# Attention scores in halves: even and odd heads in turn into two banks, the second half ahead of the FFN's gate and upward products

## The chip, the cores and the metric

The kernel runs on the 8 cores of one Trainium2 chip. Each core takes one of the eight sequences (512 tokens of 128 features) and runs the same program on it; the cores exchange nothing. The time is that of the device, in microseconds, of the slowest core. Three runs of the kernel before gave 1069.29, 1069.96 and 1071.73 us; their median is 1069.96.

A core has TensorE (matrix products, into PSUM banks of 128 partitions x 512 fp32), VectorE, ScalarE, GpSimd and SyncE (which only starts DMAs here). In the profile they are PE (PEld for its weight loads), DVE, ACT, POOL and SP. Each engine works through its own instructions in the order in which the program lists them; semaphores join the engines.

## The reference

Three parts follow each other for each sequence:

```
# 1. memory filter: x @ W1 + b, a causal band of 40 taps, @ W2 + b; residual and layernorm
# 2. six layers, each:
q, k, v = split(x_shifted @ Wqkv)              # 16 heads of 64
q = rotary(l2norm(q) * q_scale); k = rotary(l2norm(k) * k_scale)
sim = q k^T * 8 over windows of 32 tokens (own window and the one before), masked
out = softmax(sim) v ;  x = x + out @ Wo
h = x_shifted; h = layernorm(h); a, gate = split(h @ W1 + b1)
x = x + (a * gelu(gate)) @ W2 + b2
# 3. two recurrent layers and a gate over 512 tokens in order, then a mixture of 8 experts
```

Only part 2 has to do with the change. The scores `sim` of a block of 128 tokens are computed head by head as a 128 x 128 product over 64 features, onto a mask.

## The kernel before, in words

`stage_layers` treats six layers x four blocks of 128 tokens as 24 items. It runs a software pipeline of 28 steps. In step s the projections of item s are made, the scores of item s-1, the values (probabilities times v) of item s-2 and the output product and FFN of item s-3; a few pieces are one step later still. Each engine has one long list for a step, written out by hand (TensorE from L707, ScalarE from L856, GpSimd from L947, VectorE from L1178). The lists are the only order there is: an engine whose next instruction waits does nothing else.

**Scores.** `scores(s, q)` (L592) makes a quarter q = 0..3, that is four heads, in one bank, `bankS[q % 2]`. Quarters 0 and 2 are even heads (features in partitions 0 to 63), 1 and 3 odd heads (partitions 64 to 127). First the mask is written by an identity product (L605), then the four heads are added (L608; each fp32 product shows as two records of 64 rows x 128 columns). For all but a layer's first block a strip of 32 queries against the last window of the block before follows (L613 and L617). A quarter may start when the exponentials two quarters back have read its bank.

**Softmax.** VectorE takes the maximum of each head of the quarter (`maximum`, L1077), multiplies it with the key's norm factor (`offset`, L1088), ScalarE makes the four exponentials with their sums (`exponentials`, L796), VectorE inverts the sums (`invert`, L1096), and VectorE (quarters 0 and 1) or GpSimd (2 and 3) multiplies (`normalise`, L481).

**Transposes.** q, k (`turn_qk`) and the probabilities (`turn_p`) are transposed on TensorE (L571) into two banks in turn, in the fixed sequence GROUPS (L464); ScalarE copies each result out (`copy_qk` L775, `copy_p` L784). `turn(n)` waits until all groups up to n-2 are copied: `turn_p(3)` waits for `copy_qk(3)`.

**Values and output.** `values` (L638, L639) puts eight heads into bankO, alternating between column halves; ScalarE copies it (`copy_o`, L807); `output` (L652) waits for both halves' copies.

**FFN.** `gates` (L682) and `ups` (L694), gelu on ScalarE (L850), `hidden` on VectorE (L1154, three products), `ffn_output` (L704) at the head of TensorE's next step, and the residual sum `ended` on VectorE (L1163), followed by `rotate(s, 3)`.

**Old order around the change.** On TensorE: quarter 0, projection 2, quarter 1, variance, turn of k, first half of values, turn_p(2), spread, turn_p(3), projection 3, turn of q, gates, ups, quarter 2; next step: FFN output, v projection, second half of values, v projection, quarter 3, output product. On ScalarE: exponentials 0 before `copy_qk(3)`, exponentials 1 before `copy_o(1)`, exponentials 2 behind `copy_o(1)` and `copy_qk(0)`, exponentials 3 behind `copy_qk(2)`. SyncE only loads weights and copies two strips of v per item (L523, L524) once VectorE has written v.

## Time and profile before

| | us |
|---|---|
| median of three runs | 1069.96 |
| the profiled execution, device time | 1072.86 |
| its span (first to last instruction, slowest core, core 5) | 1071.0 |
| spans of the eight cores | 1065.7 to 1071.0 |
| busy in the span: PE / DVE / ACT / POOL | 919.5 / 863.6 / 670.6 / 434.2 |
| mean granted TensorE clock, by core | 0.791 to 0.800 |

The device time holds 1.9 us beside the span. The page's second part cuts the span into 40 slices of 26.8 us: the layers fill slices 4 to 25, the recurrence (where TensorE has one-column products and a half clock) the rest. Busy shares over the whole span mix these stages, and the chain that ended last is followed back only through the recurrence; what a change in the layers is worth is read from windows and instructions within them. A matmul's duration in a row includes its way through the array; how long TensorE is taken up is the distance to the next start.

### The profile page before, as it was taken

To read this page: it belongs to the slowest core of one execution; us is meant where nothing else is said; L and a number is where in the kernel's file an instruction comes from. 1 tells how busy PE (TensorE), PEld (TensorE's weight loads), DVE (VectorE), ACT (ScalarE), POOL (GpSimd) and SP (SyncE) were. 2 spreads that over 40 slices of the span, in tenths; PEclk is the share of its full clock that TensorE was granted. 3 is DMA by queue.
4 is the path that set the end of the run, shared out by engine and by line. 5 is a ranking of instruction groups with operands and counts; after the bars stand their busy time and mean duration, and the time that the engine had idled before them with its cause. 6 is when DMAs were issued, how large, how long until landed. Compare 5 with 4: busy or idle time off the path is not lost. (4 is left out here: it accounts for less than half of the span.)

```text
span 1071.0 us, 37844 instructions; the slowest of 8 cores (1065.7 to 1071.0 us)
## 1 busy us (share of the span) xinstructions
PE 919.5 (86%) x14714; PEld 735.7 (69%) x14714; DVE 863.6 (81%) x3554; ACT 670.6 (63%) x2474; POOL 434.2 (41%) x366
## 2 busy tenths in 40 slices
PE   7388999999999999999999886678878877778686
PEld 3156878878887887888788675566666666666563
DVE  7288888787788878787888722799999999999765
ACT  0136878877888888788888653455455455555433
POOL 0268677766766766677767602100000000000112
PEclk9669999989999999899999979655555555555589
DMA  3202011110201121020102000100000000000000
GB/s 107 70 10 75 21 53 28 60 53 12 76 11 54 23 73 52 12 75 12 53 14 78 11 1 1 29 5 4 3 5 4 4 4 5 4 4 5 3 0 10
DMA packets 16546, 30.10 MB, mean 28 GB/s; under 512 B 4056, under 2 KB 7408, under 8 KB 16368
## 3 DMA queue, kind: packets, MB, share of 16 engines
q1 hardware_dynamic: 16368, 27.68, 9.1%
q8 instruction: 117, 1.92, 0.7%
q14 instruction: 61, 0.50, 0.2%
HBM read 21.12 MB, written 0.26 MB: 20 GB/s over the span
## 5 line engine op out<-in xcount | busy, mean ns | idle before, releaser
L1754 DVE TENSOR_SCALAR sb_rec_scaled_w<-sb_keep_lru_w,sb_rec_state 128x128 f32<-128x128 f32 x1024 | 246.5, 281 | 1.6
L796 ACT ACTIVATE sb_lay_prob<-ps_lay_bankS,sb_lay_nmax,sb_lay_rn 128x128 f32<-128x128 f32 x384 | 171.6, 468 | 2.9 <-DVE sb_lay_nmax L1088 2.4
L541 PE MATMUL ps_lay_bankA<-sb_keep_wqkv,sb_lay_xs 128*128 128x512 f32 x432 | 143.0, 442 | 26.6 <-DVE sb_keep_wqkv L990 14.8
L912 POOL TENSOR_TENSOR sb_lay_rn<-sb_lay_floor,sb_keep_power 128x8 f32<-128x8 f32 x96 | 158.0, 1646 | 6.9 <-DVE sb_lay_floor L1068 4.5
L1800 DVE TENSOR_TENSOR_SCAN sb_rec_state<-sb_rec_factor,sb_rec_state 128x2 f32<-128x2 f32 x1024 | 143.7, 160 | 12.3 <-ACT sb_rec_factor L1660 4.4
L920 POOL TENSOR_TENSOR sb_lay_rot<-sb_lay_rot,sb_lay_rotb 128x512 f32<-128x512 f32 x96 | 123.4, 1286 | 31.7 <-DVE sb_lay_rotb L1036 31.7
L608 PE MATMUL ps_lay_bankS<-sb_lay_kT,sb_lay_qT 64*128 64x128 f32 x768 | 114.8, 291 | 0.0
L608 PEld LDWEIGHTS ps_lay_bankS<-sb_lay_kT,sb_lay_qT 64*128 64x128 f32 x768 | 96.0, 193 | 27.2 <-issue 27.2
L759 ACT ACTIVATE sb_lay_sq<-ps_lay_bankA 128x512 f32<-128x512 f32 x96 | 58.3, 608 | 73.5 <-PE ps_lay_bankA L541 73.5
L481 POOL TENSOR_TENSOR sb_lay_prob<-sb_lay_prob,sb_lay_rsum 128x512 f32<-128x512 f32 x48 | 50.4, 1050 | 132.5 <-DVE sb_lay_rsum L1096 132.5
L541 PEld LDWEIGHTS ps_lay_bankA<-sb_keep_wqkv,sb_lay_xs 128*128 128x128 f32 x432 | 74.5, 200 | 40.3 <-issue 15.1
L1447 PE MATMUL ps_keep_a0even<-sb_rec_factor,sb_rec_scaled_w 128*32 128x1 f32 x2040 | 72.5, 201 | 29.5 <-ACT sb_rec_factor L1660 6.4
L1447 PE MATMUL ps_keep_a0odd<-sb_rec_factor,sb_rec_scaled_w 128*32 128x1 f32 x2048 | 73.0, 202 | 26.1 <-DVE sb_rec_scaled_w L1754 4.8
L1660 ACT ACTIVATE sb_rec_factor<-ps_keep_a0even 128x1 f32<-128x1 f32 x256 | 43.8, 171 | 74.3 <-PE ps_keep_a0even L1447 74.2
L1660 ACT ACTIVATE sb_rec_factor<-ps_keep_a0odd 128x1 f32<-128x1 f32 x256 | 43.8, 171 | 71.3 <-PE ps_keep_a0odd L1447 71.1
L1447 PEld LDWEIGHTS ps_keep_a0even<-sb_rec_factor,sb_rec_scaled_w 128*32 128x32 f32 x2040 | 51.5, 140 | 52.1 <-DVE sb_rec_scaled_w L1754 30.8
L1447 PEld LDWEIGHTS ps_keep_a0odd<-sb_rec_factor,sb_rec_scaled_w 128*32 128x32 f32 x2048 | 52.0, 141 | 48.4 <-DVE sb_rec_scaled_w L1754 33.3
L796 ACT ACTIVATION_READ_ACCUMULATOR sb_lay_prob<-ps_lay_bankS,sb_lay_nmax,sb_lay_rn 128x1 f32 x384 | 82.0, 214 | 0.0
L1077 DVE TENSOR_REDUCE sb_lay_smax<-ps_lay_bankS 128x4 f32<-128x512 f32 x96 | 65.1, 678 | 19.6 <-PE ps_lay_bankS L617 15.7
L1447 PE MATMUL ps_rec_a1odd<-sb_rec_factor,sb_rec_scaled_w 128*32 128x1 f32 x2048 | 72.3, 200 | 4.7 <-ACT sb_rec_factor L1660 4.4
L1447 PE MATMUL ps_rec_a1even<-sb_rec_factor,sb_rec_scaled_w 128*32 128x1 f32 x2040 | 72.1, 201 | 0.9 <-ACT sb_rec_factor L1660 0.5
L1730 POOL TENSOR_TENSOR sb_rec_base<-sb_keep_x,sb_keep_xn 128x256 f32<-128x256 f32 x2 | 1.7, 837 | 175.1 <-DVE sb_rec_state L1800 175.1
(348 smaller groups left out, 2231.7 us busy)
## 6 DMA issues: line engine op xcount, KB each, us to landing
sb_keep_wraw<-att_wqkv SPq DMA_DIRECT2D x36, 256.0 KB, 6.7
sb_lay_vmix<-sb_lay_vtok SPq DMA_DIRECT2D x48, 128.0 KB, 2.3
sb_lay_wo<-att_wo SPq DMA_DIRECT2D x6, 512.0 KB, 4.8
sb_lay_w<-ffn_w SPq DMA_DIRECT2D x6, 384.0 KB, 5.1
sb_keep_wraw<-moe_w SPq DMA_DIRECT2D x6, 256.0 KB, 4.5
sb_lay_w<-ffn_w SPq DMA_DIRECT2D x6, 192.0 KB, 4.9
sb_lay_scale<-att_scale SPq DMA_DIRECT2D x6, 128.0 KB, 5.9
sb_keep_lru_w<-lru_w SPq DMA_DIRECT2D x1, 576.0 KB, 7.5
```

The source lines that it names most:

```text
L481: eng.tensor_tensor(prob[:, heads, :], prob[:, heads, :], rsum[:, heads].unsqueeze(2).broadcast_to([P, HQ, P]), ALU.mult).then_inc(done, 1)
L541: last = pe.matmul(bank[:, :], xs[a][:, i % 2, :], wqkv[c][:, j, :], start=(n == 0), stop=(n == 2))
L608: last = pe.matmul(bank[:, k * P:(k + 1) * P], qT[rows, pair, :], kT[rows, pair, i % 2, :], start=False, stop=k == HQ - 1 and u == 0, skip ...
L759: act.activation(sq[:, j % 2, :], bankA[j % 2][:, :], ACT.Square).then_inc(sq_done, 1)
L796: last = act.activation(prob[:, place, :], bankS[q % 2][:, k * P:(k + 1) * P], ACT.Exp, bias=nmax[:, place:place + 1], scale=rn[:, i % 2, ...
L912: pool.tensor_tensor(rn[:, i % 2, j, :], floor[:, i % 2, j, :], keep["power"][:, 0:1].broadcast_to([P, HB]), ALU.pow).then_inc(rn_done, 1)
L920: pool.tensor_tensor(rot[:, i % 2, j, :], rot[:, i % 2, j, :], rotb[:, j % 2, :], ALU.add).then_inc(added, 1)
L1077: dve.tensor_reduce(smax[:, heads], bankS[q % 2][:, :].rearrange("p (h e) -> p h e", e=P), AX.X, ALU.max, negate=True).then_inc(smax_done, 1)
L1447: last = pe.matmul(out[m:m + COLS, :], weights[:, m:m + COLS], src, start=start, stop=stop, skip_group_check=True)
L1660: act.activation(factor[n][:, 1, t:t + 1], column(n, t), ACT.Sigmoid, scale=-1.0).then_inc(kept_scaled[n], 1)
L1754: dve.tensor_scalar(scaled_w[n][:, t % 2, :], w[:, W_HF[n], :], v[n][:, t:t + 1], None, ALU.mult).then_inc(kept_scaled[n], 1)
L1800: dve.tensor_tensor_scan(state[n][:, BEFORE:TO, t + 1], factor[n][:, :, t], state[n][:, V:TO + 1, t], 0.0, ALU.mult, ALU.add).then_inc(v_d ...
```

## The change

- `bankS` is one tensor of two banks. `scores(s, g)` makes a half (g = 0, 1: eight heads) in place of two quarters: both masks, then the heads of the half with even and odd in turn, then both mask strips, then the strips' heads in turn. It waits for both quarters of exponentials of the half before.
- On TensorE half 0 stands where quarter 0 was. Half 1 stands behind projection 3, ahead of the turn of q, gates and ups. Nothing stands where quarters 1, 2 and 3 were.
- `maximum`, `offset` and `invert` treat a half at once. On VectorE the maximum and offset of half 0 stand where maximum 0 was; those of half 1 open the next step; invert 0 stands before the hidden products, invert 1 before rotate(s, 0).
- ScalarE makes exponentials 0 and 1 before `copy_qk(3)`, 2 before `copy_o(1)`, 3 behind `copy_qk(0)`.
- GpSimd's `normalise(2)` stands behind add(0), next to `normalise(3)`, in place of the end of the step.

```
@@ -413,3 +413,3 @@
         bankT = keep["a0"]
-        bankS = [f.ps(f"bankS{i}", [P, BANK]) for i in range(2)]
+        bankS = f.ps("bankS", [P, 2, BANK])
         bankO = f.ps("bankO", [P, BANK])
@@ -479,3 +479,3 @@
             heads = slice(q * HQ, (q + 1) * HQ)
-            eng.wait_ge(rsum_done, i * NQ + q + 1)
+            eng.wait_ge(rsum_done, i * 2 + q // 2 + 1)
             eng.tensor_tensor(prob[:, heads, :], prob[:, heads, :], rsum[:, heads].unsqueeze(2).broadcast_to([P, HQ, P]),
@@ -591,3 +591,3 @@
 
-            def scores(s, q, lag=LAG_S):
+            def scores(s, g, lag=LAG_S):
                 i = item(s, lag)
@@ -597,14 +597,16 @@
 
-                for j in (0, 2) if q < 2 else (1, 3):
+                for j in (g, 2 + g):
                     pe.wait_ge(t_out, group("t", j, i) + 1)
-                need(pe, exp_done, i * NQ + q - 1)
+                need(pe, exp_done, i * NQ + 2 * g)
                 if i == 0:
                     pe.wait_ge(keep["const_in"], 32)
-                bank = bankS[q % 2]
-                rows = slice(q % 2 * DH, (q % 2 + 1) * DH)
-                pe.matmul(bank[:, :], keep["ident16"][:, :], keep["mask"][:, min(u, 1), :], start=True, stop=False, skip_group_check=True)
+                rows = [slice(par * DH, (par + 1) * DH) for par in range(2)]
+                for par in range(2):
+                    pe.matmul(bankS[:, par, :], keep["ident16"][:, :], keep["mask"][:, min(u, 1), :], start=True, stop=False,
+                              skip_group_check=True)
                 for k in range(HQ):
-                    pair = q // 2 * HQ + k
-                    last = pe.matmul(bank[:, k * P:(k + 1) * P], qT[rows, pair, :], kT[rows, pair, i % 2, :], start=False,
-                                     stop=k == HQ - 1 and u == 0, skip_group_check=True)
+                    for par in range(2):
+                        last = pe.matmul(bankS[:, par, k * P:(k + 1) * P], qT[rows[par], g * HQ + k, :],
+                                         kT[rows[par], g * HQ + k, i % 2, :], start=False, stop=k == HQ - 1 and u == 0,
+                                         skip_group_check=True)
                 if u:
@@ -612,8 +614,10 @@
                     last_slots = lambda heads: heads.rearrange("p (k n) -> p k n", n=P)[:, :, LAST:P]
-                    pe.matmul(last_slots(bank[0:WIN, :]), keep["ident16"][:, 0:WIN], last_slots(keep["mask"][:, 1, :]), start=True,
-                              stop=False, skip_group_check=True)
+                    for par in range(2):
+                        pe.matmul(last_slots(bankS[0:WIN, par, :]), keep["ident16"][:, 0:WIN], last_slots(keep["mask"][:, 1, :]),
+                                  start=True, stop=False, skip_group_check=True)
                     for k in range(HQ):
-                        pair = q // 2 * HQ + k
-                        last = pe.matmul(bank[0:WIN, k * P + LAST:(k + 1) * P], qT[rows, pair, 0:WIN], kT[rows, pair, (i - 1) % 2, LAST:P],
-                                         start=False, stop=k == HQ - 1, skip_group_check=True)
+                        for par in range(2):
+                            last = pe.matmul(bankS[0:WIN, par, k * P + LAST:(k + 1) * P], qT[rows[par], g * HQ + k, 0:WIN],
+                                             kT[rows[par], g * HQ + k, (i - 1) % 2, LAST:P], start=False, stop=k == HQ - 1,
+                                             skip_group_check=True)
                 last.then_inc(s_ps, 1)
@@ -712,3 +716,2 @@
                 project_v(s, 1, lag=1)
-                scores(s, 3, lag=LAG_S + 1)
                 if u is not None:
@@ -730,3 +733,2 @@
                 project_qk(s, 2)
-                scores(s, 1)
                 if u is not None:
@@ -742,2 +744,3 @@
                 project_qk(s, 3)
+                scores(s, 1)
                 turn_qk(s, 0, lag=LAG_S - 1)
@@ -747,3 +750,2 @@
                     entry.pe_candidate(pe, u)
-                scores(s, 2)
 
@@ -771,3 +773,3 @@
 
-                need(act, s_ps, (i - 1) * NQ + 2 * (j % 2) + 2)
+                need(act, s_ps, (i - 1) * 2 + j % 2 + 1)
                 pairs = slice(4 * (j % 2), 4 * (j % 2) + 4)
@@ -789,3 +791,3 @@
                     return
-                act.wait_ge(max_done, i * NQ + q + 1)
+                act.wait_ge(max_done, i * 2 + q // 2 + 1)
                 if i:
@@ -795,3 +797,3 @@
                     place = q * HQ + k
-                    last = act.activation(prob[:, place, :], bankS[q % 2][:, k * P:(k + 1) * P], ACT.Exp, bias=nmax[:, place:place + 1],
+                    last = act.activation(prob[:, place, :], bankS[:, q % 2, k * P:(k + 1) * P], ACT.Exp, bias=nmax[:, place:place + 1],
                                           scale=rn[:, i % 2, q // 2, 2 * k + q % 2:2 * k + q % 2 + 1], accum_out=psum[:, place:place + 1])
@@ -862,2 +864,3 @@
                 exponentials(s, 0, lag=LAG_S + 1)
+                exponentials(s, 1, lag=LAG_S + 1)
                 copy_qk(s, 3, lag=LAG_S + 1)
@@ -874,3 +877,3 @@
                 copy_p(s, 3, lag=LAG_AV + 1)
-                exponentials(s, 1, lag=LAG_S + 1)
+                exponentials(s, 2, lag=LAG_S + 1)
                 copy_o(s, 1, lag=LAG_AV + 1)
@@ -880,3 +883,3 @@
                 copy_qk(s, 0)
-                exponentials(s, 2, lag=LAG_S + 1)
+                exponentials(s, 3, lag=LAG_S + 1)
                 next_weights(s, (2, 3), lag=1)
@@ -887,3 +890,2 @@
                     entry.act_square_x(act, u)
-                exponentials(s, 3, lag=LAG_S + 1)
                 next_weights(s, (4, 5), lag=1)
@@ -953,2 +955,3 @@
                 add(s, 0)
+                normalise(s, 2, lag=LAG_S + 1)
                 normalise(s, 3, lag=LAG_S + 1)
@@ -964,3 +967,2 @@
                 add(s, 3)
-                normalise(s, 2)
                 if s % UNITS == UNITS - 1 and s + 1 < ITEMS:
@@ -1069,3 +1071,3 @@
 
-            def maximum(s, q, lag=LAG_S):
+            def maximum(s, g, lag=LAG_S):
                 i = item(s, lag)
@@ -1073,9 +1075,7 @@
                     return
-                n = i * NQ + q + 1
-                heads = slice(q * HQ, (q + 1) * HQ)
-                dve.wait_ge(s_ps, n)
-                dve.tensor_reduce(smax[:, heads], bankS[q % 2][:, :].rearrange("p (h e) -> p h e", e=P), AX.X, ALU.max,
+                dve.wait_ge(s_ps, i * 2 + g + 1)
+                dve.tensor_reduce(smax[:, g * 2 * HQ:(g + 1) * 2 * HQ], bankS[:, :, :].rearrange("p b (h e) -> p (b h) e", e=P), AX.X, ALU.max,
                                   negate=True).then_inc(smax_done, 1)
 
-            def offset(s, q, lag=LAG_S):
+            def offset(s, g, lag=LAG_S):
 
@@ -1084,8 +1084,8 @@
                     return
-                heads = slice(q * HQ, (q + 1) * HQ)
-                dve.wait_ge(smax_done, i * NQ + q + 1)
-                dve.wait_ge(rn_done, i * NQK + q // 2 + 1)
-                dve.tensor_tensor(nmax[:, heads], smax[:, heads], rn[:, i % 2, q // 2, q % 2:HB:2], ALU.mult).then_inc(max_done, 1)
+                both = lambda t: t[:, g * 2 * HQ:(g + 1) * 2 * HQ].rearrange("p (b k) -> p b k", b=2)
+                dve.wait_ge(smax_done, i * 2 + g + 1)
+                dve.wait_ge(rn_done, i * NQK + g + 1)
+                dve.tensor_tensor(both(nmax), both(smax), rn[:, i % 2, g, :].rearrange("p (k b) -> p b k", b=2), ALU.mult).then_inc(max_done, 1)
 
-            def invert(s, q, lag=LAG_S):
+            def invert(s, g, lag=LAG_S):
                 i = item(s, lag)
@@ -1093,4 +1093,4 @@
                     return
-                heads = slice(q * HQ, (q + 1) * HQ)
-                dve.wait_ge(exp_done, i * NQ + q + 1)
+                heads = slice(g * 2 * HQ, (g + 1) * 2 * HQ)
+                dve.wait_ge(exp_done, i * NQ + 2 * g + 2)
                 dve.reciprocal(rsum[:, heads], psum[:, heads]).then_inc(rsum_done, 1)
@@ -1182,7 +1182,5 @@
                     entry.dve_total(dve, u)
-                invert(s, 0, lag=LAG_S + 1)
-                maximum(s, 2, lag=LAG_S + 1)
+                maximum(s, 1, lag=LAG_S + 1)
                 squares(s, 3, lag=1)
-                invert(s, 1, lag=LAG_S + 1)
-                offset(s, 2, lag=LAG_S + 1)
+                offset(s, 1, lag=LAG_S + 1)
 
@@ -1192,6 +1190,3 @@
                 copy_v(s, 1, lag=1)
-                maximum(s, 3, lag=LAG_S + 1)
-                invert(s, 2, lag=LAG_S + 1)
                 floors(s, 3, lag=1)
-                offset(s, 3, lag=LAG_S + 1)
                 if u is not None:
@@ -1204,2 +1199,3 @@
                     entry.dve_diag(dve, 2 * u)
+                invert(s, 1, lag=LAG_S + 1)
                 rotate(s, 0)
@@ -1208,2 +1204,3 @@
                 maximum(s, 0)
+                offset(s, 0)
                 squares(s, 1)
@@ -1211,4 +1208,2 @@
                     entry.dve_scale(dve, u)
-                invert(s, 3, lag=LAG_S + 1)
-                offset(s, 0)
                 floors(s, 0)
@@ -1223,3 +1218,2 @@
                 floors(s, 1)
-                maximum(s, 1)
                 scaling(s)
@@ -1229,3 +1223,3 @@
                     entry.dve_normed(dve, u)
-                offset(s, 1)
+                invert(s, 0)
                 hidden(s, 0)
```

## Rows read from the trace of the kernel before

**Rows 1.** Page, part 2: granted TensorE clock in tenths, 40 slices.

```profile
PEclk9669999989999999899999979655555555555589
```

**Rows 2.** Windows: stretch, length; busy PE, PEld, DVE, ACT, POOL; clock; DMA.

```profile
260.00:360.00 100.00, 98.09 (x939) 81.27 (x940) 83.67 (x227) 84.27 (x237) 72.45 (x58) 1.00 0.14 40
...
85.00:87.50 2.50, 0.00 (x0) 0.01 (x1) 2.44 (x4) 0.78 (x4) 1.50 (x2) 1.00 0.00 0
...
87.50:90.50 3.00, 2.98 (x11) 2.60 (x12) 2.97 (x7) 1.07 (x2) 1.64 (x2) 0.50 0.40 87
...
425.40:435.80 10.40, 10.40 (x71) 8.85 (x70) 5.92 (x19) 6.46 (x17) 6.64 (x6) 0.51 0.01 2
```

**Rows 3.** Waits of TensorE in the layers: total us, times, longest.

```profile
PE ps_lay_bankA L541 <- DVE sb_lay_rotb L1036: 4.2, 5, 0.8
```

**Rows 4.** Timeline of TensorE: start, us, what; one ordinary step.

```profile
352.69 0.38 PE L605 MATMUL ps_lay_bankS<-sb_keep_mask,sb_keep_ident 128*128 128x512 bf16 x1
...
374.01 0.38 PE L605 MATMUL ps_lay_bankS<-sb_keep_mask,sb_keep_ident 128*128 128x512 bf16 x1
...
374.32 1.16 PE L608 MATMUL ps_lay_bankS<-sb_lay_kT,sb_lay_qT 64*128 64x128 f32 x8
...
375.41 0.23 PE L613 MATMUL ps_lay_bankS<-sb_keep_mask,sb_keep_ident 128*32 128x128 bf16 x1
...
375.57 0.43 PE L617 MATMUL ps_lay_bankS<-sb_lay_kT,sb_lay_qT 64*32 64x32 f32 x8
...
375.93 0.96 PE L541 MATMUL ps_lay_bankA<-sb_keep_wqkv,sb_lay_xs 128*128 128x512 f32 x3
...
379.47 0.39 PE L638 MATMUL ps_lay_bankO<-sb_lay_pT,sb_lay_vtok 128*64 128x96 f32 x4
...
380.74 0.66 PE L571 MATMUL ps_keep_a0even<-sb_keep_ident,sb_lay_prob 128*128 128x128 f32 x4
...
381.46 0.60 PE L571 MATMUL ps_keep_a0odd<-sb_keep_ident,sb_lay_prob 128*128 128x128 f32 x4
...
384.36 0.38 PE L605 MATMUL ps_lay_bankS<-sb_keep_mask,sb_keep_ident 128*128 128x512 bf16 x1
...
386.97 0.94 PE L541 MATMUL ps_lay_bankA<-sb_keep_wqkv,sb_lay_xs 128*128 128x512 f32 x3
...
391.84 2.05 PE L652 MATMUL ps_lay_bankW<-sb_lay_oT,sb_lay_wo 128*128 128x128 f32 x16
...
397.07 0.38 PE L605 MATMUL ps_lay_bankS<-sb_keep_mask,sb_keep_ident 128*128 128x512 bf16 x1
```

**Rows 5.** Timeline of VectorE and ScalarE in that step.

```profile
376.04 0.69 DVE L1077 TENSOR_REDUCE sb_lay_smax<-ps_lay_bankS 128x4 f32<-128x512 f32 x1 [0.52 <-PE ps_lay_bankS L617]
...
377.50 0.46 ACT L796 ACTIVATE sb_lay_prob<-ps_lay_bankS,sb_lay_nmax,sb_lay_rn 128x128 f32<-128x128 f32 x1
...
378.82 0.46 ACT L796 ACTIVATE sb_lay_prob<-ps_lay_bankS,sb_lay_nmax,sb_lay_rn 128x128 f32<-128x128 f32 x1
...
379.58 0.60 ACT L775 ACTIVATE sb_lay_kT<-ps_keep_a0odd 128x512 f32<-128x512 f32 x1 [0.21 <-PE ps_keep_a0odd L571]
...
385.52 0.34 DVE L1154 SCALAR_TENSOR_TENSOR sb_lay_h<-ps_lay_bankO,sb_lay_vec,sb_lay_gl 128x128 f32<-128x128 f32 x1
...
387.25 0.35 DVE L1163 SCALAR_TENSOR_TENSOR sb_keep_x<-ps_lay_bankW,sb_lay_vec,sb_lay_xa 128x128 f32<-128x128 f32 x1 [1.39 <-PE ps_lay_bankW L704]
...
388.86 0.66 DVE L1077 TENSOR_REDUCE sb_lay_smax<-ps_lay_bankS 128x4 f32<-128x512 f32 x1
...
390.12 0.13 DVE L1088 TENSOR_TENSOR sb_lay_nmax<-sb_lay_smax,sb_lay_rn 128x4 f32<-128x4 f32 x1
...
390.28 0.46 ACT L796 ACTIVATE sb_lay_prob<-ps_lay_bankS,sb_lay_nmax,sb_lay_rn 128x128 f32<-128x128 f32 x1
...
393.93 0.29 DVE L1109 TENSOR_TENSOR sb_lay_xa<-sb_keep_x,ps_lay_bankW 128x128 f32<-128x128 f32 x1 [0.41 <-PE ps_lay_bankW L652]
```

## The prediction

> **What bounds the kernel now.** I read the slices of the page first, then busy time by stage, then the waits, then one step instruction by instruction. The attention and FFN layers take about 72 to 671 us; before them is the memory filter, behind them the recurrence, which the change does not touch. In the layers TensorE is busy 98.09 of 100 us, against 81 to 84 for VectorE and ScalarE and 72 for GpSimd [rows 2], and its only repeated wait of size there is one of 0.8 us at the layer boundaries, five times [rows 3]. So the layers are bound by TensorE's instruction stream; the clock is the full 2.4 GHz but for two falls to half, which show as the two 8s among the 9s of the PEclk line [rows 1, 2].
>
> The step in [rows 4] from 374.01 to 397.07 lasts 23.06 us and has no gap that matters. I cut it at four marks: first quarter of scores (374.01), fourth transpose of probabilities, turn_p(3) (381.46), end of the upward products (384.36), end of the FFN's output product, called F below (386.97), attention output product (391.84). The pieces are 7.45, 2.90, 2.61, 4.87 and 5.23 us. A quarter of scores takes 1.92 (374.01 to 375.93): mask 0.31, eight head records 1.09, mask strip 0.16, eight strip records 0.36.
>
> **Cost of a half of scores (G).** The change makes two quarters one block: two 512-column masks (0.31 + 0.26), sixteen head records, two strips (0.32), sixteen strip records, now alternating between the upper and lower 64 rows and between two banks. No row shows rows alternated. If nothing overlaps, G = 0.57 + 2.18 + 0.32 + 0.72 = 3.79. If the two row halves work wholly side by side, G = 0.57 + 1.09 + 0.32 + 0.36 = 2.34. The nearest row is the value product, which alternates column halves: 32 records with 96 or 32 columns in 1.27 us (379.47 to 380.74), 0.040 each, where the pace of the head records (0.136 for 128 columns) would give 0.068 for their mean of 64 [rows 4]. So alternation does overlap there; but rows are not columns, and the loads here are twice as wide. I take G = 2.95 for items with strips, 2.12 for a layer's first item, which has none (bounds 1.66 and 2.75).
>
> The Trainium skill speaks on both sides. Its page "TensorEngine Tiling (Array Packing)", section "Tiling Modes", says that different tiles load weights and multiply in parallel; by that the sum would take G = 2.34 and end some 24 us lower than mine. Its page "TensorE: Matmul & The Clock Gate", section "LDWEIGHTS", says that a load costs by its columns and not by its rows (128 columns: 107 ns); if loads stay in single file, that gives G of about 3.1, some 7 us more than my sum. Neither changes its sign, as the head records' spacing of 0.136 in [rows 4] enters both.
>
> **What the new order removes and adds.** If TensorE stayed the bound, a step would shrink by 4 x 1.92 - 2 x 2.95 = 1.8 us. It does not, because three waits that quarters of scores used to hide now come up. TensorE, ScalarE and VectorE each run in order.
>
> First wait: turn_p(3) needs a transpose bank that ScalarE frees with copy_qk(3), and ScalarE now has eight exponentials ahead of that copy in place of four. From the start of the scores: G, then 0.11 until the maximum starts (375.93 to 376.04), then the maximum. It is now over 1024 elements: an instruction over 128 takes 0.29 and one over 512 takes 0.66, about 1.0 ns an element, so 0.52 more. The offset then starts 1.2 after the maximum's start and the first exponential 0.16 after that; eight heads at 0.44 (377.50 to 378.82 is three of them) are 3.52; the copy takes 0.60. Sum G + 5.59 = 8.54 [rows 4, 5]. TensorE's own work up to there is G + 5.53 - 1.93 = 6.55 (the second quarter left this piece), so it waits 1.99, and the piece grows from 7.45 to 8.54: +1.09. In the old order the same chain is about 1.3 us short of mattering.
>
> Next piece, turn_p(3) to the upward products: the second half of scores stands in it, +2.95.
>
> Second wait: the third FFN hidden product ends 1.50 us after the upward products (384.36 to 385.52 + 0.34). The third quarter of scores covered that. The FFN output product can now end only at about 1.50 + 0.27 (two records) = 1.77, where it ended after 2.61: -0.84, of which 1.1 is idle.
>
> Third wait, the largest: the attention output product needs copy_o(1). In ScalarE's order the third quarter's exponentials now stand ahead of that copy, where the second quarter's stood, long ready. They need the maximum over the second half, which VectorE takes only at the head of its next step: behind the residual sum (it starts 0.28 after F, 387.25), the last rotation and then a square sum. From F: maximum starts at 388.86 - 386.97 less a reciprocal, 1.79; offset 1.26 + 0.52 less the other reciprocal, 1.68; 0.16 to the exponential; four heads 1.76; the copy 0.60. Sum 5.99, against 4.87 now: +1.12 [rows 4, 5]. TensorE has 2.94 of work there and stands 3.05.
>
> The last piece of 5.23 is unchanged. Per step with strips: 1.09 + 2.95 - 0.84 + 1.12 = +4.32, in general 2G - 1.58. For a layer's first item, whose old quarters are 1.40 (its step is 352.69 to 374.01), the same walk gives (7.71 - 6.41) + 2.12 + (1.77 - 2.09) + (5.99 - 4.35) = +4.74. Some 21 of the 28 steps hold all of it: 16 x 4.32 + 5 x 4.74 = 92.8 us.
>
> **What else moves.** VectorE merges eight small offsets and reciprocals into four and saves an overhead of about 0.1 per merged maximum; at 84% busy and off the new waits, I cost these at nothing beyond the terms above. The reciprocal of a half now waits for two quarters of exponentials: in the first half with the hidden products queued behind it (exponentials end at 7.94 of the step, hidden products need 14 or later: free); in the second with the rotation of the next item behind it, done about 2 us before the third projection needs it. GpSimd's normalise(2) moves behind add(0) and next to normalise(3): two of about 1 us, ended by 4 where the transpose needs it at 5.9: free. SyncE's queue has no instruction moved; its copies of v tokens wait for VectorE's copies of v, about 1 us later, used a step on. The weight split of two blocks between the hidden products and the residual sum (each about an 0.66 instruction) was covered by scores: +0.7 in five steps, 3.5 in all.
>
> **The clock.** TensorE was never idle within ordinary steps; now it is for 1.99, 1.08 and 3.05 us in each. Rows at such gaps: after 2.5 us without work (85.0 to 87.5) the next 3.0 us were granted half, 1.2 GHz [rows 2], which costs 1.5. At the five boundaries with a 0.8 us wait twice and a shorter one between [rows 3], two falls followed; the one of 425.4 to 435.8 cost half of its 10.4 us, 5.2 [rows 2]. I charge 1.5 per step behind the third wait, and 2/5 x 5.2 = 2.1 behind the other two, halved because a slower TensorE ahead of a wait loses nothing: 2.55 x 21 = 53.6. Bounds: 0, and 5.2 in each step. The two old falls (10.4) are in the profile already and drop out.
>
> Sum: 92.8 + 3.5 + 53.6 - 10.4 = +139.5 on the profiled execution's 1072.86, so 1212. That execution lies 2.9 above the median of the runs, 1069.96; against the median the forecast is 1210.
>
> **The rivals.**
> (a) Same chains, but the clock holds: 1210 - 54 = 1156. For it: three of the five boundary stalls went without a fall. Against: each new gap group is longer than those.
> (b) The change does not do what it says, rows don't overlap, G = 3.79: 16 x 1.68 + 5 x 1.26 = 33 more, 1243.
> (c) The clock falls in every step for 5.2: 21 x 2.65 = 56 more, 1266; with (b), about 1300.
> (d) The other side: TensorE stays the bound. This takes the third wait to vanish, thus the second half's exponentials to start early, which is so only if VectorE reaches that maximum before the hidden products. Then a step loses 1.8 us (1.36 in a layer's first item): 16 x 1.8 + 5 x 1.36 = 36 less, 1034. It decides once the three waits together fall under 1.8 us; I find 6.1. Even at G = 2.34 a step costs +3.1.
>
> **How the numbers follow.** Forecast 0.44, (a) 0.24, (b) 0.13, (c) 0.11, (d) 0.06, no change by offsetting errors 0.02. The least of the slower cases is G = 2.34 with no falls: 16 x 3.1 + 5 x 3.8 - 10.4 = +58, 1128; the most is G = 3.79 with a fall in every step, +228, 1298. The range is 1125 to 1300. Differences under 0.2% can't be told from none here: faster 0.06, same 0.02, slower 0.92.
>
> **What would show it.** In the profile after: head records of a half spaced 0.07 to 0.14 us and the block G near 2.95; steps of about 27 to 30 us in place of 23; the attention output product waiting on ScalarE's copy_o for about 3 us a step, turn_p(3) on ScalarE's copy for about 2, the FFN output product on VectorE's hidden for about 1; TensorE's busy share in the layers falling from 98% toward 80%; more slices with a clock under full. ScalarE's exponentials of the third quarter would wait for VectorE's offset. I am wrong if TensorE still has no gaps between the value product and the output product.

## The result, and the profile after

The changed kernel takes 1170.11 us (median of 4 runs, 1164.97 to 1185.19) against 1070.26 for the kernel before in the same session; over undisturbed runs the ratio is 1.0916, 95% interval 1.087 to 1.0962, thus about 1168 us. (Ratios leave out runs that were disturbed on the chip and medians don't, so the two can differ a little; the comparisons below go by the ratios.) The profiled execution took 1164.97, its span is 1163.1 (before: 1071.0), and all of the 92.1 us between the spans comes from the layers: the last record of the FFN's output product starts at 671.9 us before and at 764.7 after. The forecast was 1210: the sign and the mechanism held, the size came out 42 us too large.

First the slices and the waits. The page after, with the granted clock in tenths over 40 slices, and its row on ScalarE's exponentials (busy, mean ns, idle before them and who ended it):

```profile
PEclk9569888989998999899989996965555555555589
...
L798 ACT ACTIVATE sb_lay_prob<-ps_lay_bankS,sb_lay_nmax,sb_lay_rn 128x128 f32<-128x128 f32 x384 | 170.8, 469 | 77.1 <-DVE sb_lay_nmax L1088 76.9
```

Busy time by stretch, same columns as [rows 2]:

```profile
260.00:360.00 100.00, 79.84 (x807) 66.06 (x815) 65.39 (x171) 70.25 (x198) 59.95 (x48) 0.95 0.10 29
```

And what TensorE waited for in the layers, 85 to 700 us (total, times, longest):

```profile
PE ps_lay_bankW L656 <- issue: 71.9, 20, 5.2
PE ps_lay_bankW L678 <- DVE sb_lay_diag L1136: 27.9, 21, 1.7
PE ps_keep_a0odd L571 <- ACT sb_lay_kT L777: 18.0, 22, 2.7
PE ps_lay_bankW L708 <- DVE sb_lay_h L1154: 11.3, 21, 0.5
```

Where TensorE was busy for 98.09 of 100 us it is now for 79.84, and no other engine took its place: all five do less per microsecond. That is the picture of engines waiting for one another, not of a new bound. [rows 3] had one of 4.2 us; now four kinds of wait add up to 129 us, most of it ahead of the attention output product (L656). (Other waits at the layer boundaries are not in [rows 3]; from 100 to 560 us TensorE was idle for 9.5 us before in all, and is for 101 now.) The profile names no releaser there ("issue"), since a copy by ScalarE (L809) ends just ahead of it; the timeline below shows that. ScalarE's exponentials waited 77.1 us for VectorE's offset; in the page before it was 2.9.

One step, to be read beside [rows 4]. TensorE's timeline after (start, duration, what; in brackets the idle time before it and its releaser):

```profile
431.41 0.96 PE L541 MATMUL ps_lay_bankA<-sb_keep_wqkv,sb_lay_xs 128*128 128x512 f32 x3
...
435.96 0.49 PE L678 MATMUL ps_lay_bankW<-sb_lay_diag,sb_keep_ones 128*128 128x128 f32 x2 [1.12 <-DVE sb_lay_diag L1136]
437.25 0.63 PE L571 MATMUL ps_keep_a0odd<-sb_keep_ident,sb_lay_prob 128*128 128x128 f32 x4 [0.80 <-ACT sb_lay_kT L777]
...
443.17 0.98 PE L708 MATMUL ps_lay_bankW<-sb_lay_h,sb_lay_w 128*128 128x128 f32 x6 [0.54 <-DVE sb_lay_h L1154]
443.90 0.94 PE L541 MATMUL ps_lay_bankA<-sb_keep_wqkv,sb_lay_xs 128*128 128x512 f32 x3
...
450.08 3.53 PE L656 MATMUL ps_lay_bankW<-sb_lay_oT,sb_lay_wo 128*128 128x128 f32 x16 [3.08 <-issue]
453.37 0.94 PE L541 MATMUL ps_lay_bankA<-sb_keep_wqkv,sb_lay_xs 128*128 128x512 f32 x3
```

The block of scores starts at about 429.2 (the record of its first mask is missing). Cut at the forecast's five marks, the step of 27.6 us reads (the upward products' end is their last start plus six records of 0.113):

| piece | before | forecast | after |
|---|---|---|---|
| scores to turn_p(3) | 7.45 | 8.54 | 8.05 |
| to the end of the upward products | 2.90 | 5.85 | 5.23 |
| to F (443.90) | 2.61 | 1.77 | 1.42 |
| to the output product (450.08) | 4.87 | 5.99 | 6.18 |
| to the next scores | 5.23 | 5.23 and the clock's 2.55 | 6.69 |

The last piece is longer only because the output product takes 3.29 in place of 1.8: the clock has fallen behind the wait. Four steps of a layer last 27.04, 27.60, 27.60 and 30.33 us, 112.6 together, against 93.2 before where no clock fell.

The third wait one step earlier, on ScalarE and VectorE, to be read beside [rows 5]:

```profile
418.00 1.22 DVE L1077 TENSOR_REDUCE sb_lay_smax<-ps_lay_bankS 128x8 f32<-128x1024 f32 x1
...
419.92 0.46 ACT L798 ACTIVATE sb_lay_prob<-ps_lay_bankS,sb_lay_nmax,sb_lay_rn 128x128 f32<-128x128 f32 x1 [2.48 <-DVE sb_lay_nmax L1088]
...
421.67 0.60 ACT L809 ACTIVATE sb_lay_oT<-ps_lay_bankO 128x512 f32<-128x512 f32 x1
```

TensorE's output product starts at 422.37, 0.10 after that copy ends. This is the chain of the forecast: the maximum (1.22), the offset, four exponentials, the copy, then TensorE.

### The profile page after: what moved, and what is told of

Read it like the earlier page. It is cut to its first block and busy times, and to the rows that moved or that the text cites. A ratio compares the mean times of both kernels' runs of the same rounds, so it can differ in the third digit from the quotient of the medians.

```text
span 1163.1 us, 37554 instructions; the slowest of 8 cores (1154.2 to 1163.1 us)
## 1 busy us (share of the span) xinstructions
PE 886.6 (76%) x14665; PEld 709.7 (61%) x14714; DVE 836.2 (72%) x3410; ACT 661.5 (57%) x2474; POOL 432.0 (37%) x366
## 3 DMA queue, kind: packets, MB, share of 16 engines
q8 instruction: 117, 1.92, 0.7%
## 5 line engine op out<-in xcount | busy, mean ns | idle before, releaser
L798 ACT ACTIVATE sb_lay_prob<-ps_lay_bankS,sb_lay_nmax,sb_lay_rn 128x128 f32<-128x128 f32 x384 | 170.8, 469 | 77.1 <-DVE sb_lay_nmax L1088 76.9
L541 PE MATMUL ps_lay_bankA<-sb_keep_wqkv,sb_lay_xs 128*128 128x512 f32 x432 | 146.5, 451 | 22.4 <-DVE sb_keep_wqkv L992 13.6
L656 PE MATMUL ps_lay_bankW<-sb_lay_oT,sb_lay_wo 128*128 128x128 f32 x384 | 82.9, 405 | 76.9 <-issue 75.9
L656 PEld LDWEIGHTS ps_lay_bankW<-sb_lay_oT,sb_lay_wo 128*128 128x128 f32 x384 | 77.8, 310 | 85.8 <-issue 85.8
L541 PEld LDWEIGHTS ps_lay_bankA<-sb_keep_wqkv,sb_lay_xs 128*128 128x128 f32 x432 | 77.7, 208 | 36.5 <-issue 13.8
L1154 DVE SCALAR_TENSOR_TENSOR sb_lay_h<-ps_lay_bankO,sb_lay_vec,sb_lay_gl 128x128 f32<-128x128 f32 x72 | 22.4, 346 | 97.6 <-PE ps_lay_bankO L698 97.6
L1077 DVE TENSOR_REDUCE sb_lay_smax<-ps_lay_bankS 128x8 f32<-128x1024 f32 x48 | 58.5, 1219 | 28.0 <-PE ps_lay_bankS L620 21.1
L1038 DVE TENSOR_TENSOR sb_lay_rotb<-ps_lay_bankA,sb_lay_tab 128x256 f32<-128x256 f32 x192 | 71.3, 412 | 0.0
```

The lines of the kernel that those rows point to most:

```text
L541: last = pe.matmul(bank[:, :], xs[a][:, i % 2, :], wqkv[c][:, j, :], start=(n == 0), stop=(n == 2))
L656: last = pe.matmul(psWO, wo[:, l % 2, p, :], oT[:, p, :], start=(p == 0), stop=(p == NPAIR - 1))
L798: last = act.activation(prob[:, place, :], bankS[:, q % 2, k * P:(k + 1) * P], ACT.Exp, bias=nmax[:, place:place + 1], scale=rn[:, i % 2, ...
L1038: last = dve.tensor_tensor(rotb[:, j % 2, :].rearrange("p (h e) -> p h e", e=DH)[:, :, a:a + H2], part[:, :, c:c + H2], sin, ALU.mult)
L1077: dve.tensor_reduce(smax[:, g * 2 * HQ:(g + 1) * 2 * HQ], bankS[:, :, :].rearrange("p b (h e) -> p (b h) e", e=P), AX.X, ALU.max, negate=T ...
```

## The experiments

All use one yardstick, the kernel before, at 1070 to 1071 us in each session. Names: G is a half of the scores, F the end of the FFN's output product, as in the prediction.

### What a half of the scores costs

**Rows apart.** The eight records of the upper rows first, then the eight of the lower:

```diff
-                for k in range(HQ):
-                    for par in range(2):
+                for par in range(2):
+                    for k in range(HQ):
```

(the strips alike).

> The changed kernel with the alternation alone undone: within a half the four even heads come first, then the four odd ones, same banks, same place in every list. Theory 1 (upper and lower rows work side by side only when they alternate): a half of scores goes from about 2.2 us back to about 3.8, twice per item, and since a half stands wholly on the chain that sets the step, that is 2 x 1.6 us in items with strips and 2 x 1.1 in the others: about 62 us more, 1230. Rival (the gain came from issuing both masks together and from fewer switches between full and half rows): the half stays near 2.2 and the time near 1168.

Measured: 1223.0 us, ratio 1.1391 (1.1327 to 1.1456). TensorE's timeline of one half in this kernel, then of one in alternated order at full clock (a later kernel, "maximum late" below, where no record is missing):

```profile
453.13 0.59 PE L605 MATMUL ps_lay_bankS<-sb_keep_mask,sb_keep_ident 128*128 128x512 bf16 x2
453.65 1.71 PE L609 MATMUL ps_lay_bankS<-sb_lay_kT,sb_lay_qT 64*128 64x128 f32 x16
455.29 0.29 PE L616 MATMUL ps_lay_bankS<-sb_keep_mask,sb_keep_ident 128*32 128x128 bf16 x2
455.51 0.59 PE L620 MATMUL ps_lay_bankS<-sb_lay_kT,sb_lay_qT 64*32 64x32 f32 x16
456.03 0.96 PE L541 MATMUL ps_lay_bankA<-sb_keep_wqkv,sb_lay_xs 128*128 128x512 f32 x3
```

```profile
459.67 0.59 PE L605 MATMUL ps_lay_bankS<-sb_keep_mask,sb_keep_ident 128*128 128x512 bf16 x2
460.20 1.16 PE L609 MATMUL ps_lay_bankS<-sb_lay_kT,sb_lay_qT 64*128 64x128 f32 x16
461.29 0.29 PE L616 MATMUL ps_lay_bankS<-sb_keep_mask,sb_keep_ident 128*32 128x128 bf16 x2
461.50 0.44 PE L620 MATMUL ps_lay_bankS<-sb_lay_kT,sb_lay_qT 64*32 64x32 f32 x16
461.88 0.96 PE L541 MATMUL ps_lay_bankA<-sb_keep_wqkv,sb_lay_xs 128*128 128x512 f32 x3
```

Read the starts: alternated, the sixteen head records take 1.09 us, as long as eight did in [rows 4]: 0.068 each, full overlap. G is 461.88 - 459.67 = 2.21. Apart they take 1.64 and G is 2.90, which is almost what I had taken for the alternated order. Two halves in each of 21 steps at 0.69 are 29 us (fewer in items without strips); the ratios differ by 51 us, so some 20 are left. I put them down to the clock, whose mean over 100 to 560 us is 0.88 here and 0.91 in the changed kernel; no run shows that by itself. That the time came near the 1230 expected is luck: the half was to go to 3.8 and went to 2.90, and the falls of the clock, which the expectation left out, filled the gap.

The Trainium skill's page "TensorEngine Tiling (Array Packing)", section "Tiling Modes", says that different tiles load weights and multiply in parallel. The 0.068 us a record agrees with it. The prediction had weighed against it an estimate from the Trainium skill's page "TensorE: Matmul & The Clock Gate", section "LDWEIGHTS": at 107 ns a load, sixteen in single file would need 1.71 us. They took 1.09.

### The three waits

**Filler in the third wait.** Twelve products of 128x128 into a free bank ahead of the output product, their result unused:

```diff
+                filling(s)
                 output(s)
```

> The changed kernel with twelve extra 128x128 fp32 products (their result is overwritten) placed in TensorE's list ahead of the attention output product, where it stands idle for 3.1 us in each step; the wait itself stays. Theory 1 (the idle stretch is what lets the clock fall, and the fall costs 1.5 us a step): the output product takes 1.8 us in place of 3.3, the clock stays full, time 1168 - 21 x 1.5 = about 1137. Rival (the clock falls for another reason, or the filling delays the output product as much as it saves): 1168 or a little above.

Measured: 1165.98 us, ratio 1.0885 (1.0857 to 1.0914): nothing gained. TensorE's timeline shows why:

```profile
446.46 2.02 PE L656 MATMUL ps_lay_bankW<-sb_lay_oT,sb_lay_wo 128*128 128x128 f32 x16 [0.41 <-issue]
448.24 0.94 PE L541 MATMUL ps_lay_bankA<-sb_keep_wqkv,sb_lay_xs 128*128 128x512 f32 x3
...
460.10 1.09 PE L571 MATMUL ps_keep_a0odd<-sb_keep_ident,sb_lay_prob 128*128 128x128 f32 x4 [0.81 <-ACT sb_lay_kT L786]
460.84 1.63 PE L541 MATMUL ps_lay_bankA<-sb_keep_wqkv,sb_lay_xs 128*128 128x512 f32 x3
```

The output product is back at 1.78 us, so the filler did hold the clock there. But in three of a layer's four steps the fall now comes behind turn_p(3), where four transposing records and a projection take 1.09 and 1.63 in place of 0.63 and 0.94. A fall that is held off behind one wait came behind the next; to count falls by place, each alone, was wrong.

**The maximum early.** VectorE's maximum and offset of the second half between the inversion and the first hidden product, in place of the head of its next step:

```diff
                 invert(s, 0)
+                maximum(s, 1)
+                offset(s, 1)
                 hidden(s, 0)
```

> The changed kernel with VectorE's maximum and offset of the second half moved from the head of the next step to just ahead of the hidden products, where VectorE is idle for 3.9 us. Theory 1 (the third wait is the chain residual sum, last rotation, maximum, offset, exponentials, copy of bankO): the exponentials start right behind ScalarE's table load, the wait for the output product falls from 3.1 to about 0.7 us, and with it the clock's fall of 1.5: 4.0 x 21 = 84 us less, about 1084. Rival (ScalarE's own load sets that chain, so the exponentials start no earlier than before): within 10 us of 1168.

Measured: 1109.2 us, ratio 1.0368 (1.029 to 1.0447). Waits of TensorE, 85 to 700 us:

```profile
PE ps_lay_bankW L678 <- DVE sb_lay_diag L1136: 31.9, 22, 1.9
PE ps_keep_a0odd L571 <- ACT sb_lay_kT L777: 17.9, 22, 2.6
PE ps_lay_bankW L656 <- issue: 13.0, 22, 2.0
PE ps_lay_bankA L541 <- DVE sb_lay_xs L1016: 9.5, 5, 1.9
```

The third wait falls from 71.9 to 13.0 us, and with it goes more than half of the loss: it was the third wait, and it was where the maximum stands. Of the 25 us by which I missed, a part is the clock's: a step from 395.52 to 419.31 has no fall and lasts 23.79, the one from 496.14 to 521.49 has one behind turn_p(3) and lasts 25.35. This row shows its clock (0.57):

```profile
504.50:507.50 3.00, 3.00 (x13) 1.54 (x13) 0.72 (x3) 2.31 (x4) 3.00 (x3) 0.57 0.01 5
```

With the third wait gone the fall went, as with the filler, to the next one, but only in some of the steps. Another part comes from the layer boundaries, where TensorE now waits for the shifted x (9.5 us, 5 times). The rest I haven't assigned.

**Copy first.** ScalarE's copy of k and q of group 3 ahead of the eight exponentials:

```diff
-                exponentials(s, 0, lag=LAG_S + 1)
-                exponentials(s, 1, lag=LAG_S + 1)
                 copy_qk(s, 3, lag=LAG_S + 1)
+                exponentials(s, 0, lag=LAG_S + 1)
+                exponentials(s, 1, lag=LAG_S + 1)
```

> The changed kernel with ScalarE's copy of the transposed k (copy_qk(3)) ahead of the first half's eight exponentials in place of behind them. Theory 1 (the fourth transpose of probabilities waits for that copy only): its wait of 0.8 goes, but VectorE's diagonal still holds the product before it (1.1 to 1.6 us), so 0.9 us a step, about 20 us less, 1148. Rival (the next thing, the second half of scores waiting for the exponentials, gives it all back): 1168, no change.

Measured: 1141.12 us, ratio 1.0653 (1.0619 to 1.0687), 28 us less than the changed kernel. The wait of 18.0 us for the copy is gone from the list; the one for the diagonal is still there with 25.7. I had expected 20; where the other 8 come from is open.

**Diagonal early.** The wait for the diagonal (L678) stood in no part of the forecast. It comes from VectorE's order, where the variance plus epsilon stands behind the rotation of group 1 and the maximum ahead of both:

```diff
-                rotate(s, 1)
                 ...
                 epsilon(s)
+                rotate(s, 1)
                 ...
                 diagonal(s)
```

> The changed kernel with one edit on VectorE: the variance plus epsilon stands ahead of the rotation of group 1, as does nothing else, so that GpSimd's root runs beside the rotation and the diagonal is ready behind it. In the changed kernel TensorE waits for that diagonal 1.12 to 1.63 us in a step (27.9 us, 21 times) and then 0.80 us more for ScalarE's copy of k ahead of turn_p(3) (18.0 us, 22 times). Theory (the last wait decides: the copy of k, behind eight exponentials, ends at the same time whatever the diagonal does, at most what that copy itself gains counts): the diagonal's wait falls by some 0.6 us or goes, the wait for k's copy grows by as much, and the time stays within 5 us of the changed kernel's 1168. Rival (both waits add up): 0.6 to 1.1 us less in each of 21 steps, 1145 to 1155.

Measured: 1171.42 us, ratio 1.0925 (1.089 to 1.096), the same as the changed kernel. Waits of TensorE:

```profile
PE ps_keep_a0odd L571 <- ACT sb_lay_kT L777: 34.3, 22, 2.7
PE ps_lay_bankW L678 <- DVE sb_lay_diag L1136: 12.3, 21, 0.9
```

15.6 us left the one row and 16.3 came onto the other. So of 27.9 us in the second largest row none was worth anything by itself: the copy behind eight exponentials ends at its own time, as the forecast's first chain has it. What the forecast called a first wait of 1.99 us is the sum of the two brackets of the timeline, 1.12 + 0.80 = 1.92.

**The second half behind the upward products.** TensorE's order alone, with the scores of the second half ahead of the FFN's output product, not ahead of the gates:

```diff
-                scores(s, 1)
                 turn_qk(s, 0, lag=LAG_S - 1)
                 gates(s)
                 ups(s)
                 ...
+                scores(s, 1)
```

> The changed kernel with one thing moved: the second half of scores stands behind the upward products in place of ahead of the turn of q, gates and ups. Theory 1 (the FFN output product waits for the hidden products because nothing covers them): the piece before the upward products loses 2.2 us, the piece behind them grows from 1.8 to 2.9; 1.1 us a step less, about 1145. Rival (the hidden products' wait is not on the chain): 1168.

Measured: 1171.96 us, ratio 1.0831 (1.0786 to 1.0877), some 9 us less than the changed kernel by the ratios, where I had expected 23; the two intervals just overlap. The wait for the hidden products is gone from the list. But the clock's mean over 100 to 560 us went from 0.91 to 0.89; TensorE's timeline and, below it, the busy time by stretch have a fall in a place where the changed kernel has none:

```profile
436.08 1.08 PE L571 MATMUL ps_keep_a0odd<-sb_keep_ident,sb_lay_prob 128*128 128x128 f32 x4 [0.80 <-ACT sb_lay_kT L777]
```

```profile
436.00:439.00 3.00, 2.92 (x11) 2.55 (x12) 0.98 (x4) 2.58 (x4) 3.00 (x4) 0.50 0.00 0
```

The step before, from 400.71 to 426.94, is 26.23 us against 27.04, the 0.8 us of the hidden products' wait; the step with the fall is 28.29 against 27.60.

### All orders moved together

If the loss is the orders' and not the alternation's, a kernel that keeps the alternated halves and lets all three engines follow them must gain. **New order**: the second half of scores ahead of the FFN's output product; on ScalarE the copy of group 3 first, one quarter of exponentials behind it, the next behind the copies and the affine step, then the copy of group 0 and the second output copy, and the last two quarters behind them; on VectorE epsilon and the diagonal ahead of square sums and floors, the second half's maximum behind the third hidden product.

> The alternating halves kept, the order around them redone so that none of the three waits stands on them. TensorE: second half behind the upward products. ScalarE: copy_qk(3) ahead of the exponentials, the second quarter's exponentials behind the layernorm's affine, copy_qk(0) and copy_o(1) ahead of the third quarter's exponentials. VectorE: epsilon and rotate(1) right behind the first offset, then the diagonal; maximum and offset of the second half behind the hidden products. Theory 1 (alternation frees 3.3 us of TensorE per item, and the changed kernel lost only through its order): steps of about 21 us against 23.1 before, 21 x 2.2 = 46 us under the kernel before, about 1025 to 1035. Rival (the alternation cannot pay because VectorE or ScalarE, at 17 to 18 us of work a step, bound the pipeline with their order): 1070 or more.

Measured: 1063.17 us, ratio 0.9925 (0.9897 to 0.9953): faster than before, by 8 and not by the 35 to 45 I expected. TensorE's saved time does not all become time gained: from 100 to 560 us it is idle for 54 us, where it was for 9.5 in the kernel before.

**Maximum late**: the same, with that maximum and offset at the end of the step, behind the last rotation.

```diff
                 hidden(s, 2)
-                maximum(s, 1)
-                offset(s, 1)
                 next_weights(s, (0, 1))
                 ended(s)
                 rotate(s, 3)
+                maximum(s, 1)
+                offset(s, 1)
```

> The same as b1_new_order, but VectorE's maximum and offset of the second half behind the residual sum and the last rotation. Theory 1: ScalarE copies bankO ahead of these exponentials now, so their lateness no longer reaches TensorE's output product; the last rotation comes 1.2 us earlier and the v projection does not wait for it: within 5 us of b1_new_order either way. Rival (exponentials late by 1.2 us delay the normalisation and the next transposes): 20 us or more above it.

Measured: 1055.61 us, ratio 0.9845 (0.9817 to 0.9874), 8 us under the one before it. What TensorE waited for in the new order, then with the maximum late:

```profile
PE ps_lay_bankA L541 <- DVE sb_lay_rotb L1038: 25.2, 26, 2.5
PE ps_lay_bankA L541 <- DVE sb_lay_vtok L1054: 9.8, 17, 3.3
```

```profile
PE ps_lay_bankA L541 <- DVE sb_lay_vtok L1054: 20.1, 17, 2.9
PE ps_lay_bankA L541 <- DVE sb_lay_xs L1016: 13.3, 5, 2.7
```

In the first the maximum stood ahead of the rotation that frees TensorE's projection bank; in the second it stands ahead of the copy of v that frees another one.

**New order, rows apart**: the new order with the loops of the first experiment.

> The same as b1_new_order with the alternation undone (four even heads, then four odd ones). Theory 1: TensorE's work in a step goes up by 2 x 1.6 us (2 x 1.1 in a layer's first item), to about 23 us, so that it bounds the step again as before the change: about 1070, 40 above b1_new_order. Rival (b1_new_order is bound by VectorE and ScalarE, so that TensorE has room): less than 15 above it.

Measured: 1089.02 us, ratio 1.0165 (1.0127 to 1.0203), 26 us above the new order by the ratios. This is the worth of the alternation where TensorE's time counts: 2 x 0.69 us in 21 steps is 29 us at most.

**Copy of v first**: maximum late, with VectorE's first copy of v ahead of the maximum, and the shift directly behind the offset.

```diff
-                squares(s, 3, lag=1)
+                copy_v(s, 0, lag=1)
+                maximum(s, 1, lag=LAG_S + 1)
+                offset(s, 1, lag=LAG_S + 1)
                 if s:
                     shift_unit(s, lag=0)
-                copy_v(s, 0, lag=1)
+                squares(s, 3, lag=1)
                 copy_v(s, 1, lag=1)
                 ...
                 rotate(s, 3)
-                maximum(s, 1)
-                offset(s, 1)
```

> The late-maximum kernel with one change on VectorE: the first copy of v stands ahead of the second half's maximum and offset, and the shift follows them directly, ahead of the squares of group 3 and the second copy. In the late-maximum kernel TensorE's first projection of an item waits 1.12 us in a step (20.1 us in the layers, 17 times) for that copy, which starts at 455.06 because the maximum (1.22), the offset (0.55), the squares (0.68) and the shift (1.07) stand ahead of it. Theory (the wait is the queue's order): the bank is free at about 452.3, the next thing the projection needs is the shifted x, at 455.0 to 455.3, so 0.6 to 0.9 us of the 1.12 go in each of some 21 steps: 1037 to 1043 us. Rival (another chain of about the same length takes over, the exponentials of the second half, which start 0.1 us later): no change, 1052 to 1060.

Measured: 1055.04 us, ratio 0.9857 (0.9843 to 0.987): no change, the rival's number. TensorE's waits:

```profile
PE ps_keep_a0odd L571 <- ACT sb_lay_qT L777: 25.0, 22, 2.0
PE ps_lay_bankA L541 <- DVE sb_lay_xs L1016: 13.0, 8, 2.6
```

The 20.1 us for v went, and 25.0 us for ScalarE's copies ahead of turn_p(0) came. Ahead of them in ScalarE's queue stand the second output copy, a table load of 1.28, eight exponentials and a square.

**Table load early**: the kernel above with one exponential of 128x1 ahead of the second output copy, so that it carries the table load.

```diff
                 copy_qk(s, 0)
+                early_load(s)
                 copy_o(s, 1, lag=LAG_AV + 1)
```

> The kernel with v's copy first, and on ScalarE one exponential of 128x1 ahead of the copy of the second half's attention output, where ScalarE was idle for 2.07 us: it carries ScalarE's table load (1.28 us), which until now stood behind that copy and ahead of the exponentials of the second half. Theory (ScalarE's chain copy, load, eight exponentials, square, two copies now ends last: turn_p(0) waits 25.0 us in 22 steps for it): the exponentials start when the offset is there, at 385.2 in place of 385.8, so 0.5 to 0.6 us in each of 21 steps and the wait shrinks to about 0.4: 1042 to 1046 us. Rival (GpSimd's or VectorE's work takes the place at once, or the load's place doesn't matter): within 3 us of 1055.

Measured: 1050.06 us, ratio 0.9797 (0.9776 to 0.9818), the fastest kernel of the study, 6.4 us under the one before by the ratios, where I had expected 9 to 13. ScalarE's timeline, of copy of v first and of this one:

```profile
383.79 0.60 ACT L809 ACTIVATE sb_lay_oT<-ps_lay_bankO 128x512 f32<-128x512 f32 x1 [1.64 <-PE ps_lay_bankO L643]
384.40 1.28 ACT L798 ACT_TABLE_LOAD   x1
385.70 0.46 ACT L798 ACTIVATE sb_lay_prob<-ps_lay_bankS,sb_lay_nmax,sb_lay_rn 128x128 f32<-128x128 f32 x1
```

```profile
430.78 1.28 ACT L807 ACT_TABLE_LOAD   x1
432.08 0.20 ACT L807 ACTIVATE sb_lay_warm<-sb_lay_gl 128x1 f32<-128x1 f32 x1
432.85 0.60 ACT L816 ACTIVATE sb_lay_oT<-ps_lay_bankO 128x512 f32<-128x512 f32 x1 [0.57 <-PE ps_lay_bankO L644]
434.45 0.46 ACT L799 ACTIVATE sb_lay_prob<-ps_lay_bankS,sb_lay_nmax,sb_lay_rn 128x128 f32<-128x128 f32 x1 [1.00 <-DVE sb_lay_nmax L1096]
```

The load now lies in what was idle time. From VectorE's residual sum (which starts at 381.81 and at 430.87) the first exponential starts after 3.89 and 3.58, 0.31 us less. The offset is what it waits for now, with VectorE full from the residual sum on. It would be wrong to take 0.31 times 21, 6.5, for the account of the 6.4: between starts of the output product only two of a layer's four steps are shorter by that (22.2 to 21.9 and 22.5 to 22.2), a third is by 0.1, and the one at the boundary isn't. That makes some 4 us; the rest I haven't assigned. The wait ahead of turn_p(0), which was to shrink to about 0.4 us a step, did so only in part; on core 3 of both kernels, copy of v first and then this one:

```profile
PE ps_keep_a0odd L571 <- ACT sb_lay_qT L777: 28.7, 22, 2.0
```

```profile
PE ps_keep_a0odd L572 <- ACT sb_lay_qT L778: 20.7, 22, 2.0
```

**Shift first**: as copy of v first, with the shift also ahead of the maximum, the inversion of the second half behind VectorE's squares of group 0, and the last quarter of exponentials behind ScalarE's square and copies.

> As the kernel with v's first copy ahead, and the shift also ahead of the maximum, with the inversion of the second half's sums behind the squares of group 0 on VectorE, and ScalarE's square of group 0 and its copies of groups 1 and 2 ahead of the last quarter of exponentials. The shifted x is then there at 453.3, ahead of the output product's end at 454.77, and the offset of the second half comes out at 454.9 in place of 453.4. Theory (all of the 1.12 us goes, and the later quarter of exponentials has slack until turn_p(3), 1.5 us): 1.1 us in each of 21 steps, and about 1 us more at each of the five boundary steps where TensorE waits 2.7 us for the shift: 1025 to 1033 us. Rival (the normalisation of the last quarter on GpSimd, now behind an inversion at about 460.2, delays the roots of groups 0 and 1 behind it and with them the first scores of the next item): slower than the kernel with v's copy ahead, 1045 to 1070.

Measured: 1089.43 us, ratio 1.0183 (1.0158 to 1.0209): 35 us slower than copy of v first, more than its rival said. The largest wait is one I had not named:

```profile
PE ps_lay_bankS L605 <- ACT sb_lay_prob L798: 28.7, 43, 1.1
```

The first scores of the next item write the banks that the last quarter of exponentials still reads; moved back, that quarter held them, in both halves (43 times). The row accounts for 24 us over the 4.8 it had; the rest I haven't assigned.

## Why the prediction was right and where it was off

**TensorE's stream was the bound, and three waits take over.** Right. Busy share 79.84% where "toward 80%" was forecast, steps of 27.0 to 30.3 where "27 to 30" was.

**First wait.** Right in mechanism and size: 1.92 us idle against 1.99. It showed under two names, as the diagonal was late too; diagonal early showed that this second name changes nothing.

**Second wait.** Right in kind, too large in size: the piece is 1.42 where 1.77 was forecast, the idle time 0.54 where I had about 1.1. In the step where no other fall came, the second half behind the upward products gave back 0.8 us.

**Third wait.** Right: 3.08 us idle against 3.05, and F to the output product 6.18 against 5.99. The maximum early took the row from 71.9 to 13.0 us and the time down by 59.

**G.** The step that failed first. I took 2.95 between bounds of 2.34 and 3.79, midway, by a neighbour (the value product, whose records overlap only in part); it is 2.21, and 1.66 in a layer's first item where 2.12 was taken. The lower bound itself was 0.13 too high, mostly in the masks of the strips (0.21 in place of 0.32). In the sum: 16 x 2 x 0.74 + 5 x 2 x 0.46 = 28 us too much. The page of the Trainium skill that I had cited for full overlap would have put the forecast 24 us nearer. What spoke against it, loads in single file, had no row in the trace at all, and by that should have had less weight.

**The clock.** The second step that failed. I charged 2.55 us per step, 1.5 behind the third wait and 1.05 behind the others. A layer's four steps are 112.6 - 93.2 = 19.4 us longer. With G as measured the chains give 3 x (2 x 2.21 - 1.58) + (2 x 1.66 + 0.50) + 0.7 = 13.0, and 6.4 are left, 1.6 a step (some 0.2 of it the pieces' own, 26.11 without the clock where the chains give 25.9). Read in stretches of 0.5 us, the trace after has 24 falls between 85 and 700 us, about one in each step: 18 that take 1.7 us of full clock and 6, five of them at layer boundaries, that take 3.4. Behind the third wait it was sized right (the output product lost 1.47 to 1.5); behind the first two there is none in an ordinary step. That is (2.55 - 1.6) x 21 = 20 us too much.

The two make 48 us, and 47 lie between the forecast on the profiled execution, 1212, and its 1165. The last steps, where the layers run out, have falls in both kernels that no term of mine named: 8.5 us of full clock near 613 us before, 3.4 and 6.8 near 702 and 712 after; they cancel to within 2 us. The lower end of the range, 1128, leaves out the 3.5 us for the weight split that the upper end has; with them it is 1132, and nothing hangs on it.

**The rivals.** (a), no fall in the new steps, named 1156 and came nearest to the time by number, yet its mechanism is not what happened: the clock does fall in about every step, and (a) is near only by luck: the clock's 1.6 us in 21 steps, 34 us that it leaves out, nearly make up for a G that was 28 too large. (b), no overlap, is out: 0.068 us a record. (c), a long fall in each step, is out. (d) asked for the third wait to vanish; the maximum early took most of it away and the kernel was still 39 us slower than before, since the first two waits stayed and some of the falls moved to them. Its other condition, all three waits together under 1.8 us, was the one that decides; the kernels with all orders moved come near it (in the new order the waits of the step from 384 to 406 us add up to 1.7, in other places) and are faster.

## What to carry to other kernels

When two pieces of work are merged into one, list for each engine what stood between them: here a saving of 2 x (3.84 - 2.21) = 3.3 us of TensorE's time in a step cost 5.5 us of waits and 1.5 of clock, because four things that TensorE needed early, directly or through another engine (a copy, a hidden product, a maximum, another copy), were now queued behind a block of double length. Move the other engines' orders in the same edit, and price each candidate by the wait that ends last: 27.9 us in a row of waits were worth nothing, and 20.1 us in another one moved to the next row. Where only the rate of an operation is unknown and rows give no more than its ends, put the rate that a documented rule names among the likely ones, and let what no row shows weigh little.
